# Last stage of a four-layer graph network: VectorE's copies, rows, low parts and additions ahead of the next group's softmax

## The chip, the cores and the metric

One core of one Trainium2 chip runs the kernel. The metric is the device time of one launch in microseconds; smaller is better. "us" is microseconds throughout, "ns" nanoseconds.

## What is computed

The input is x (128 graphs of 64 nodes with 384 features, float32) and a 0/1 adjacency matrix for each graph. Four layers follow each other, each in the form

```
h = max(layernorm(x), 0)
x = x + layer(h, adj, weights)
```

The change touches the last layer alone, an attention with 12 heads of 32 features:

```
q, k, v = h @ Wq.T, h @ Wk.T, h @ Wv.T + bv      # split into 12 heads
a = q k^T * 384**-0.5 + adj                       # a row that is all zero is masked out
a = softmax(a)
o = (a v) @ Wo.T + bo
```

## The kernel before

**Tiling.** The 8192 rows of x are 16 groups of 512 rows; a group is four tiles t = 0 to 3 of 128 rows (two graphs each). The kernel runs six stages one after the other over the 16 groups; the last (kind `att3`, `G.third` is true) is the attention above. Every matrix product with weights is made of three products of float32r parts (high by high, high by low, low by high), so that a `project` is 9 matmuls.

**Order of work.** Each engine runs its own queue in an order written out by hand, in functions `a_body(g, F, X)`. One call finishes group g, does the projections and the first half of the softmax of the next group F, and prepares the normalised and transposed input of the group after that, X. Engines wait for each other on semaphores that count finished steps; `after(engine, "name", group, k)` is such a wait. An engine works strictly in its written order. The last stage's groups take the branches of `third`.

**Steps by name** (t is a tile, half is half of the heads, c one of three feature chunks):

- TensorE (PE): `a_part(F, j)` j = 0 to 5 projects q and k (L672), j = 6 to 9 projects v of tile j - 6 (L675); `a_score(g, t)` makes the scores (L829); `a_turn_p(g, t, half)` transposes the probabilities (L840); `a_mix(g, t)` multiplies by v (L852); `a_out(g, t)` multiplies by Wo (L885); `a_turn(F, X, c)` transposes the normalised input (L660). Its body begins `a_turn_p(g,0,0)`, `part(0)`, `a_turn_p(g,0,1)`, `a_score(g,2)`, `part(1)`, `a_mix(g,0)`, `part(2)`, `a_turn_p(g,1,0)`, `part(3)`, `a_turn_p(g,1,1)`, `a_score(g,3)`, and ends `part(7)`, `a_mix(g,2)`, `turn_next(2)`, `a_turn_p(g,3,0)`, `part(8)`, `a_turn_p(g,3,1)`, `a_score(F,1)`, `a_out(g,2)`, `a_mix(g,3)`, `part(9)`, `a_out(g,3)`.
- VectorE (DVE): `a_soft(g, t)` scales the scores and adds the adjacency (three L1538) and takes the row maximum and the maximum of absolute values (L1544, L1546); `a_sums(g, t)` sums the exponentials and inverts (L1554 to L1558); `nat(t)`, that is `a_nat`, copies v out of PSUM with its bias (four L1505, "copies"); `low(c)`, that is `split_h`, makes the low part of X's input (L1376); `a_keep_o(g, t)` makes the low part of the mixed rows (L1566, "rows"); `a_add_x(g, t)` adds the layer's output to x (L1588, "additions"); `stats_of(X, half)` and `shift_of(X)` make the statistics of X's layer norm (L1350 to L1360, L1368). The body begins `stats_of(X,0)`, `a_sums(g,1)`, `stats_of(X,1)`, `a_soft(g,2)`, `shift_of(X)`, `a_keep_o(g,0)`.
- GpSimd (POOL): `a_shift(g, t)` subtracts the maximum (L526), `a_weigh(g, t)` multiplies by the inverse sum (L534), `a_add(g, t)` adds the output bias bo to x (L546, the semaphore `xb`, which `a_add_x` waits for).
- ScalarE (ACT): `a_exps(g, t)` the exponential (L1198); `turned(j)`, that is `a_keep`, q and k out of PSUM (L1191); `a_keep_p(g, t, half)` the transposed probabilities out of PSUM (L1205); `a_keep_o(g, t)` the high part of the mixed rows (L1212); `norms(t)` applies the layer norm (L1116); `tops(c)`, that is `take_h`, relu and the high part of X's input (L1124). The body begins `a_keep_p(g,0,0)`, `a_exps(g,1)`, `turned(0)`, `a_keep_p(g,0,1)`, `turned(1)`, `a_keep_o(g,0)`, `norms(0)`, `turned(2)`, `a_keep_p(g,1,0)`.

For a tile the softmax goes from engine to engine: `a_soft` (DVE), `a_shift` (POOL), `a_exps` (ACT), `a_sums` (DVE), `a_weigh` (POOL), `a_turn_p` (PE), `a_keep_p` (ACT), `a_mix` (PE).

The waits that the last stage's matmuls have ahead of them and that matter here: part 7 waits for `a_add_x(g,1)`, part 8 for `nat(1)`, part 9 for `nat(2)`, the next body's part 0 for `nat(3)`, `a_out(g,3)` for `a_keep_o(g,3)` and `a_add_x(g,2)`, `a_score(F,1)` for the three L1538 of `a_soft(F,0)`, `a_mix(F,0)` and `a_turn_p(F,1,1)` for the `a_keep_p` ahead of them.

Of the kernel before, what the change touches and what calls it, by code (L numbers as in the profile page):

```python
# [146 lines left out]
def graph_layers(nc, x_in, adj, adj_q, adj_t, w_all, v_all, v_cols, beta, masks, x_mid, z_mid, out):  # L147
# [5 lines left out]
    with ExitStack() as ctx:  # L153
# [119 lines left out]
        def settle(eng):  # L273

            eng.sem_inc(settled, 1)
# [183 lines left out]
        def _(pool):  # L459
# [78 lines left out]
            def a_add(g, t):  # L538

                x_t = x_ring[:, bass.ds(g.slot, 1), t].rearrange("p a f -> p (a f)")  # L540
                if t == 0:
                    pool.wait_ge(ld["x_in"].sem(g), ld["x_in"].at(g))
                    after(pool, "z", g, T - 1)
                if g.third:
                    settle(pool)
                    done(nc.gpsimd.tensor_tensor(x_t, x_t, rows(g)[:, 1], ALU.add), "xb")  # L546
                else:
                    after(pool, "o", g, t)
                    settle(pool)
                    done(nc.gpsimd.tensor_tensor(x_t, x_t, o_n[:, t % 2], ALU.add), "xr")  # L550

            def a_body(g, F, X):
                a_weigh(g, 1)
                if X:
                    norm_root(X)
                a_shift(g, 2)
                a_add(g, 0)
                a_weigh(g, 2)
                a_shift(g, 3)
                a_add(g, 1)  # L560
                a_weigh(g, 3)
                if F:
                    a_shift(F, 0)
                a_add(g, 2)
                if F:
                    a_weigh(F, 0)
                    a_shift(F, 1)
                a_add(g, 3)

            def c_attend(G):  # L570

# [530 lines left out]
        def _(act):  # L1102
# [105 lines left out]
            def a_keep_o(g, t):  # L1208
                if g.third:
                    after(act, "av", g, t)  # L1210
                    after(act, "y", g, t - 2)
                    done(nc.scalar.activation(o_hi[:, t % 2], ob[:, 0:H], ACT.Identity), "o")  # L1212

            def a_body(g, F, X):
                def turned(j):
                    if F:
                        a_keep(F, j)

                def norms(*ts):
                    if X:  # L1220
                        normed(X, *ts)

                def tops(c):
                    if X:
                        take_h(F, X, c)
                a_keep_p(g, 0, 0)
                a_exps(g, 1)
                turned(0)
                a_keep_p(g, 0, 1)
                turned(1)  # L1230
                a_keep_o(g, 0)
                norms(0)
                turned(2)
                a_keep_p(g, 1, 0)
                a_exps(g, 2)
                turned(3)
                a_keep_p(g, 1, 1)
                norms(1, 2)
                turned(4)
                a_keep_o(g, 1)  # L1240
                norms(3)
                turned(5)
                a_keep_p(g, 2, 0)
                tops(0)
                a_exps(g, 3)
                a_keep_p(g, 2, 1)
                tops(1)
                a_keep_o(g, 2)
                tops(2)
                a_keep_p(g, 3, 0)  # L1250
                if F:
                    a_exps(F, 0)
                a_keep_p(g, 3, 1)
                a_keep_o(g, 3)

            def c_exps(G):
                for t in range(T):
# [78 lines left out]
        def _(dve):  # L1336
# [189 lines left out]
            def a_soft(g, t):  # L1526

                b = t % 2
                third = g.third
                if t == 0 and third:  # L1530
                    dve.wait_ge(ld["adj_in"].sem(g), ld["adj_in"].at(g))
                bias = adjc if third else biasc
                after(dve, "s", g, t)
                after(dve, "tp", g, 2 * t - 3)
                if g.index == 0 and t == 0:
                    dve.wait_ge(st["xr"].sem, st["xr"].base[g.n])
                for c in range(C):
                    ins = nc.vector.scalar_tensor_tensor(  # L1538
                        out=s_sb[:, b, c * HC:(c + 1) * HC], in0=s_bank[:, :, c * S:(c + 1) * S],
                        scalar=SCALE3 if third else SCALE1,  # L1540
                        in1=bias[:, g.par, t].unsqueeze(1).to_broadcast([P, HC, S]), op0=ALU.mult, op1=ALU.add)
                done(ins, "stt")
                after(dve, "stt", g, t)
                done(nc.vector.tensor_reduce(mx[:, b], s_sb[:, b], AX.X, ALU.max), "mxr")  # L1544
                if third:
                    done(nc.vector.tensor_reduce(am[:, b], s_sb[:, b], AX.X, ALU.max,  # L1546
                                                 apply_absolute_value=True), "absr")

            def a_sums(g, t):

                b = t % 2
                if g.third:
                    after(dve, "ex", g, t)
                    done(nc.vector.tensor_reduce(sums[:, b], s_sb[:, b], AX.X, ALU.add), "sm")  # L1554
                    after(dve, "sm", g, t)
                    done(nc.vector.reciprocal(sums[:, b], sums[:, b]), "rc")
                    after(dve, "rc", g, t)
                    done(nc.vector.scalar_tensor_tensor(out=rinv[:, b], in0=am[:, b], scalar=0.0,  # L1558
                                                        in1=sums[:, b], op0=ALU.is_gt, op1=ALU.mult), "ri")

            def a_keep_o(g, t):

                b = t % 2
                if g.third:
                    after(dve, "o", g, t)
                    done(nc.vector.tensor_tensor(o_lo[:, b], ob[:, 0:H], o_hi[:, b].bitcast(F32),  # L1566
                                                 ALU.subtract), "olo")
                else:
                    mixed = ob[:, 0:PAIRS * (2 * HD + 2)].rearrange("p (i n) -> p i n", i=PAIRS)
                    after(dve, "av", g, t)  # L1570
                    done(nc.vector.reciprocal(rinv[:, b].rearrange("p (i e) -> p i e", e=2),
                                              mixed[:, :, 2 * HD:]), "ri")
                    after(dve, "ri", g, t)
                    after(dve, "xr", g, t - 2)
                    done(nc.vector.tensor_tensor(
                        heads(o_n[:, b]), mixed[:, :, 0:2 * HD].rearrange("p i (e d) -> p i e d", d=HD),
                        rinv[:, b].rearrange("p (i e) -> p i e", e=2).unsqueeze(3).to_broadcast(
                            [P, PAIRS, 2, HD]), ALU.mult), "o")

            def a_add_x(g, t):  # L1580

                if not g.third:
                    return
                x_t = x_ring[:, bass.ds(g.slot, 1), t].rearrange("p a f -> p (a f)")
                after(dve, "xb", g, t)
                after(dve, "y", g, t)
                src = bank_of(g + 1, Y_SLOT[t])[:, 0:H]
                done(nc.vector.tensor_tensor(x_t, src, x_t, ALU.add), "xr")  # L1588

            def a_body(g, F, X):  # L1590
                def low(c):
                    if X:
                        split_h(F, X, c)

                def nat(t):
                    if F:
                        a_nat(F, t)
                if X:
                    stats_of(X, 0)
                a_sums(g, 1)  # L1600
                if X:
                    stats_of(X, 1)
                a_soft(g, 2)
                if X:
                    shift_of(X)
                a_keep_o(g, 0)
                next_w(F, X, 0)
                a_sums(g, 2)
                a_soft(g, 3)
                a_add_x(g, 0)  # L1610
                if F:
                    a_bias(F)
                a_keep_o(g, 1)
                next_w(F, X, 1)
                low(0)
                nat(0)
                a_sums(g, 3)
                a_add_x(g, 1)
                low(1)
                if F:  # L1620
                    a_soft(F, 0)
                nat(1)
                a_keep_o(g, 2)
                low(2)
                if F:
                    a_sums(F, 0)
                nat(2)
                if F:
                    a_soft(F, 1)
                a_add_x(g, 2)  # L1630
                a_keep_o(g, 3)
                nat(3)
                a_add_x(g, 3)

            def c_nat(G, i):

# [269 lines left out]
```

## Time and profile before

| | us |
|---|---|
| median of 3 runs | 2906.34 |
| runs | 2903.7, 2906.34, 2906.69 |
| profiled execution, its own time | 2908.89 |
| its span, first to last instruction | 2907.1 |
| mean granted TensorE clock | 0.991 |

The trace is of one execution. Times in it count from the start of the span. The last stage fills the trace from about 2273 us to the end. Spans of VectorE and ScalarE instructions overlap the next one's start by up to 0.1 us, so that the step from one start to the next is a little less than the busy time.

### The profile page before, as it was taken

The page shows a single profiled execution, that of the slowest core. Times are in us where ns is not written, and L with a number is a line of the kernel's source. Part 1 is how long each engine was busy: PE and PEld are TensorE (multiplying, and loading weights), DVE is VectorE, ACT ScalarE, POOL GpSimd, SP SyncE. Part 2 cuts the span into 40 slices and gives each one's busy share as a digit, 9 for nine tenths or more (in the row PEclk, how much of TensorE's full clock was granted, in tenths as well). Part 3 has the DMA queues.
Part 4 walks back from the last instruction along what each step waited for, and adds up shares of the span by engine and source line. Part 5 has one row for each costly group of instructions (what it writes and reads, how often), then busy time and mean ns, then how long its engine had stood idle before and what let it go on. Part 6 is the DMA issues. An engine that isn't in the chain of part 4 may idle for free.

```text
span 2907.1 us, 64341 instructions
## 1 busy us (share of the span) xinstructions
PE 2761.9 (95%) x26048; PEld 2339.1 (80%) x26048; DVE 1950.7 (67%) x4550; ACT 1036.6 (36%) x1985; POOL 954.9 (33%) x874
## 2 busy tenths in 40 slices
PE   6999999999999999999999999999999899999997
PEld 5888887888877888887888888888887777877776
DVE  4554454555567767768777776777777777777775
ACT  2333433333334444443333332222223344444342
POOL 1222113444443333333111111344344344444443
PEclk9999999999999999999999999999999999999999
DMA  3222332333411211121221232223323101111101
GB/s 91 67 77 77 101 107 73 109 109 109 128 58 49 64 57 49 60 86 57 72 72 54 66 102 82 86 83 104 104 92 99 46 27 49 48 49 49 38 25 36
DMA packets 197320, 211.45 MB, mean 73 GB/s; under 512 B 72736, under 2 KB 197024, under 8 KB 197024
## 3 DMA queue, kind: packets, MB, share of 16 engines
q1 hardware_dynamic: 197024, 207.33, 23.2%
q8 instruction: 207, 3.39, 0.5%
q14 instruction: 89, 0.73, 0.1%
HBM read 131.80 MB, written 75.50 MB: 71 GB/s over the span
## 4 chain that ended last, share of the span: by engine, by line
PE 78%; DVE 12%; issue 5%; ACT 2%; POOL 2%; DMA 1%; SPq 0%; POOLq 0%; DVEq 0%; ACTq 0%
PE psum L675 31%; PE psum L672 28%; DVE v_x L1505 4%; PE psum L723 3%; PE psum L990 3%; PE psum L660 3%; PE psum L840 2%; PE psum L885 2%; PE psum L829 2%; DVE room L1538 2%; PE psum L975 2%; PE psum L739 2%; PE psum L861 1%; DVE room L1554 1%; DVE fast L1376 1%
## 5 line engine op out<-in xcount | busy, mean ns | idle before, releaser
L675 PE MATMUL psum<-fast 128*128 128x384 f32 x5760 | 1097.1, 342 | 56.4 <-DVE v_x L1505 34.7
L675 PEld LDWEIGHTS psum<-fast 128*128 128x128 f32 x5760 | 995.1, 189 | 117.9 <-DVE v_x L1505 45.9
L672 PE MATMUL psum<-fast 128*128 128x512 f32 x3456 | 861.1, 400 | 10.4 <-ACT room L1191 3.7
L672 PEld LDWEIGHTS psum<-fast 128*128 128x128 f32 x3456 | 637.5, 189 | 164.8 <-issue 25.1
L526 POOL TENSOR_TENSOR room<-room 128x768 f32<-128x768 f32 x128 | 188.8, 1475 | 415.0 <-DVE room L1544 259.6
L1645 DVE TENSOR_TENSOR room<-psum,rows 128x384 f32<-128x384 f32 x384 | 212.4, 553 | 134.1 <-PE psum L675 134.0
L1135 ACT ACTIVATE room<-psum 128x512 f32<-128x512 f32 x192 | 114.7, 597 | 391.7 <-PE psum L672 391.7
L660 PE MATMUL psum<-mask,z_sb 128*128 128x128 f32 x1152 | 178.0, 285 | 53.9 <-ACT z_sb L1116 22.6
L1116 ACT ACTIVATE z_sb<-x_ring,negb,rstd 128x384 f32<-128x384 f32 x256 | 167.8, 701 | 120.4 <-DVE negb L1368 120.3
L1505 DVE TENSOR_TENSOR v_x<-psum,rows 64x192 f32<-64x192 f32 x512 | 181.4, 354 | 28.8 <-PE psum L675 23.6
L660 PEld LDWEIGHTS psum<-mask,z_sb 128*128 128x128 f32 x1152 | 130.8, 143 | 84.6 <-issue 36.1
L1205 ACT ACTIVATE room<-psum 128x384 f32<-128x384 f32 x256 | 124.6, 487 | 188.8 <-PE psum L840 188.7
L476 POOL TENSOR_TENSOR rstd<-ve,halfs 128x4 f32<-128x4 f32 x64 | 65.2, 1019 | 339.4 <-DVE ve L1360 329.4
L534 POOL TENSOR_TENSOR room<-room 128x768 f32<-128x768 f32 x64 | 94.4, 1475 | 215.3 <-DVE room L1558 215.3
L1423 DVE TENSOR_TENSOR room<-psum,rows 128x384 f32<-128x384 f32 x128 | 70.8, 555 | 135.9 <-PE psum L675 135.9
L1414 DVE SCALAR_TENSOR_TENSOR x_ring<-room,x_ring 128x384 f32<-128x384 f32 x128 | 97.4, 794 | 89.8 <-POOL room L507 89.8
L505 POOL TENSOR_TENSOR room<-room,rows 128x384 f32<-128x384 f32 x128 | 137.4, 1074 | 55.3 <-ACT room L1155 39.0
L1383 DVE TENSOR_TENSOR fast<-room,fast 128x512 fp32r<-128x512 f32 x192 | 149.6, 779 | 6.6
L507 POOL TENSOR_TENSOR room<-room,rows 128x384 f32<-128x384 f32 x128 | 140.7, 1099 | 10.0
L1350 DVE BATCH_NORM_STATS2 stats<-x_ring 128x6 f32<-128x384 f32 x256 | 126.4, 546 | 16.2 <-DMA beta_sb<-beta 14.4
L840 PE MATMUL psum<-mask,room 128*128 128x128 f32 x768 | 128.1, 276 | 9.2 <-ACT room L1205 5.4
L578 POOL TENSOR_TENSOR room<-room,adjc 128x256 f32<-128x256 f32 x32 | 23.9, 746 | 331.4 <-ACT room L1262 331.4
(96 smaller groups left out, 3573.5 us busy)
## 6 DMA issues: line engine op xcount, KB each, us to landing
x_ring<-x_mid SPq DMA_DIRECT2D x64, 768.0 KB, 4.5
x_mid<-x_ring SPq DMA_DIRECT2D x48, 768.0 KB, 4.1
x_ring<-x_in SPq DMA_DIRECT2D x32, 768.0 KB, 4.6
z_mid<-x_ring SPq DMA_DIRECT2D x32, 768.0 KB, 4.1
z_sb<-z_mid SPq DMA_DIRECT2D x32, 768.0 KB, 6.4
out<-x_ring SPq DMA_DIRECT2D x16, 768.0 KB, 3.9
w_raw<-w_all SPq DMA_DIRECT2D x19, 576.0 KB, 7.1
adjc<-adj SPq DMA_DIRECT2D x64, 128.0 KB, 3.9
```

The costliest lines, as they stand in the source:

```text
L505: done(nc.gpsimd.tensor_tensor(y_t[:, t], y_t[:, t], rows(g)[:, r], ALU.mult), "m1")
L507: done(nc.gpsimd.tensor_tensor(y_t[:, t], y_t[:, t], rows(g)[:, r + 1], ALU.add), "m2")
L526: done(nc.gpsimd.tensor_tensor(s_sb[:, b], s_sb[:, b], mx[:, b].unsqueeze(2).to_broadcast([P, HEADS, S]), ALU.subtract), "sub")
L660: mm = nc.tensor.transpose(by_half[:, t // 2, t % 2] if X.kind == "gnn" else dst[:, t * P:(t + 1) * P], z_sb[:, t, c * P:(c + 1) * P], ident)
L672: mm = nc.tensor.matmul(dst, wpart[s_][:, c, c_out * P:(c_out + 1) * P], hpart[:, c, 0:GT], start=(k == 0), stop=(k == 3 * C - 1))
L675: mm = nc.tensor.matmul(dst[:, 0:H], hpart[:, c, row:row + P], wpart[s_][:, c, :], start=(k == 0), stop=(k == 3 * C - 1))
L840: mm = nc.tensor.transpose(tp[:, i * P:(i + 1) * P], s_sb[:, t % 2, u:u + 2].rearrange("p h k -> p (h k)"), ident)
L1116: done(nc.scalar.activation(z_sb[:, t], x_ring[:, bass.ds(g.slot, 1), t].rearrange("p a f -> p (a f)"), ACT.Identity, bias=negb[:, t:t + 1 ...
L1350: done(nc.vector.bn_stats(stats[:, t], x_ring[:, bass.ds(g.slot, 1), t].rearrange("p a f -> p (a f)")), "bn")
L1383: done(nc.vector.tensor_tensor(lo, src, hi.bitcast(F32), ALU.subtract), "lo")
L1505: ins = nc.vector.tensor_tensor(v_x[e * S:(e + 1) * S, t, a, :, e * HD:(e + 1) * HD], src[own, f].rearrange("p (i d) -> p i d", d=HD), row ...
L1645: done(nc.vector.tensor_tensor(lin3[m][:, t], bank_of(G, G_SLOT[i])[:, 0:H], rows(G)[:, m], ALU.add), "evac_n")
```

## The change

In the last stage only, four queues are reordered; no instruction is added, removed or resized. VectorE, from `nat(0)` to the end of the body:

| before | after |
|---|---|
| sums(g,3), add(g,1), low 1, soft(F,0), nat 1, keep_o(g,2), low 2, sums(F,0), nat 2, soft(F,1), add(g,2), keep_o(g,3), nat 3, add(g,3) | add(g,1), sums(g,3), low 1, nat 1, keep_o(g,2), low 2, soft(F,0), nat 2, add(g,2), keep_o(g,3), sums(F,0), nat 3, add(g,3), soft(F,1) |

GpSimd does the bias of tile 3 right behind that of tile 2, ahead of `a_weigh(F,0)` and `a_shift(F,1)`. ScalarE's `a_exps(F,0)` moves from between the two halves of `a_keep_p(g,3)` to behind `a_keep_o(g,3)`. The other attention stage keeps its order (the `else` branch spells it out without the steps that are empty there).

```
@@ GpSimd, a_body
                 a_add(g, 2)
+                if g.third:
+                    a_add(g, 3)
                 if F:
                     a_weigh(F, 0)
                     a_shift(F, 1)
-                a_add(g, 3)
+                if not g.third:
+                    a_add(g, 3)
@@ ScalarE, a_body
                 a_keep_p(g, 3, 0)
-                if F:
+                if F and not g.third:
                     a_exps(F, 0)
                 a_keep_p(g, 3, 1)
                 a_keep_o(g, 3)
+                if F and g.third:
+                    a_exps(F, 0)
@@ VectorE, a_body, behind low(0) and nat(0)
-                a_sums(g, 3)
-                a_add_x(g, 1)
-                low(1)
-                if F:
-                    a_soft(F, 0)
-                nat(1)
-                a_keep_o(g, 2)
-                low(2)
-                if F:
-                    a_sums(F, 0)
-                nat(2)
-                if F:
-                    a_soft(F, 1)
-                a_add_x(g, 2)
-                a_keep_o(g, 3)
-                nat(3)
-                a_add_x(g, 3)
+                if g.third:
+                    a_add_x(g, 1)
+                    a_sums(g, 3)
+                    low(1)
+                    nat(1)
+                    a_keep_o(g, 2)
+                    low(2)
+                    if F:
+                        a_soft(F, 0)
+                    nat(2)
+                    a_add_x(g, 2)
+                    a_keep_o(g, 3)
+                    if F:
+                        a_sums(F, 0)
+                    nat(3)
+                    a_add_x(g, 3)
+                    if F:
+                        a_soft(F, 1)
+                else:
...
```

## Rows read from the trace of the kernel before

**Rows 1.** The page: busy time of each engine, share of the span, instructions

```profile
PE 2761.9 (95%) x26048; PEld 2339.1 (80%) x26048; DVE 1950.7 (67%) x4550; ACT 1036.6 (36%) x1985; POOL 954.9 (33%) x874
```

**Rows 2.** Timeline, PE: start us, us, instruction, idle before it and releaser

```profile
2568.00 0.49 PE L840 MATMUL psum<-mask,room 128*128 128x128 f32 x3
...
2578.78 1.83 PE L885 MATMUL psum<-fast 128*128 128x384 f32 x9
...
2582.30 1.84 PE L675 MATMUL psum<-fast 128*128 128x384 f32 x9 [0.54 <-DVE x_ring L1588]
...
2584.91 0.66 PE L660 MATMUL psum<-mask,z_sb 128*128 128x128 f32 x4
...
2587.11 1.86 PE L675 MATMUL psum<-fast 128*128 128x384 f32 x9 [1.21 <-DVE v_x L1505]
...
2594.96 1.83 PE L885 MATMUL psum<-fast 128*128 128x384 f32 x9 [0.58 <-DVE fast L1566]
2596.63 0.49 PE L840 MATMUL psum<-mask,room 128*128 128x128 f32 x3
...
2602.45 0.92 PE L852 MATMUL psum<-room,v_x 128*64 128x64 f32 x24
...
2834.36 1.83 PE L885 MATMUL psum<-fast 128*128 128x384 f32 x9 [0.58 <-DVE fast L1566]
```

**Rows 3.** Timeline, DVE, end of the same body

```profile
2582.76 1.08 DVE L1538 SCALAR_TENSOR_TENSOR room<-psum,adjc 128x256 f32<-128x256 f32 x3
...
2587.56 0.68 DVE L1376 SCALAR_TENSOR_TENSOR fast<-psum,fast 128x512 fp32r<-128x512 f32 x1
2588.21 0.95 DVE L1554 TENSOR_REDUCE room<-room 128x12 f32<-128x768 f32 x1
...
2589.55 1.46 DVE L1505 TENSOR_TENSOR v_x<-psum,rows 64x192 f32<-64x192 f32 x4
...
2593.89 0.55 DVE L1588 TENSOR_TENSOR x_ring<-psum,x_ring 128x384 f32<-128x384 f32 x1
...
2594.82 1.45 DVE L1505 TENSOR_TENSOR v_x<-psum,rows 64x192 f32<-64x192 f32 x4
```

**Rows 4.** Timeline, POOL, the same stretch: shift, bias, weigh

```profile
2585.82 1.47 POOL L526 TENSOR_TENSOR room<-room 128x768 f32<-128x768 f32 x1 [2.62 <-DVE room L1546]
2587.25 1.02 POOL L546 TENSOR_TENSOR x_ring<-x_ring,rows 128x384 f32<-128x384 f32 x1
2589.71 1.47 POOL L534 TENSOR_TENSOR room<-room 128x768 f32<-128x768 f32 x1 [1.44 <-DVE room L1558]
```

**Rows 5.** Timeline, ACT: end of that body, head of the next

```profile
2585.61 0.60 ACT L1124 ACTIVATE fast<-psum 128x512 fp32r<-128x512 f32 x1
...
2587.33 0.85 ACT L1198 ACTIVATE room<-room 128x768 f32<-128x768 f32 x1 [0.75 <-POOL room L526]
...
2599.24 0.60 ACT L1191 ACTIVATE room<-psum 128x512 f32<-128x512 f32 x1 [0.86 <-PE psum L672]
2599.74 0.48 ACT L1205 ACTIVATE room<-psum 128x384 f32<-128x384 f32 x1
```

**Rows 6.** Timeline, DVE and ACT, head of the second body (sums, soft, norm)

```profile
2319.11 0.95 DVE L1554 TENSOR_REDUCE room<-room 128x12 f32<-128x768 f32 x1
...
2322.14 1.09 DVE L1538 SCALAR_TENSOR_TENSOR room<-psum,adjc 128x256 f32<-128x256 f32 x3
...
2325.29 0.71 ACT L1116 ACTIVATE z_sb<-x_ring,negb,rstd 128x384 f32<-128x384 f32 x1 [0.68 <-DVE negb L1368]
```

**Rows 7.** Timeline, PE and DVE, last body

```profile
2889.14 1.83 PE L885 MATMUL psum<-fast 128*128 128x384 f32 x9 [0.55 <-DVE fast L1566]
...
2890.70 0.95 DVE L1554 TENSOR_REDUCE room<-room 128x12 f32<-128x768 f32 x1 [1.60 <-ACT room L1198]
```

**Rows 8.** Windows, last body: us; busy (instructions) of PE, PEld, DVE, ACT, POOL; clock; DMA

```profile
2876.40:2880.10 3.70, 2.10 (x75) 1.73 (x75) 2.89 (x7) 1.56 (x3) 1.47 (x1) 1.00 0.60 217
...
2881.30:2885.60 4.30, 4.30 (x62) 3.60 (x62) 2.17 (x7) 1.22 (x2) 2.65 (x3) 0.61 0.00 0
```

More of the change, by code:

```diff
@@ L1616, in a_body @@
                 nat(0)
-                a_sums(g, 3)
-                a_add_x(g, 1)
-                low(1)
-                if F:
-                    a_soft(F, 0)
-                nat(1)
-                a_keep_o(g, 2)
-                low(2)
-                if F:
-                    a_sums(F, 0)
-                nat(2)
-                if F:
-                    a_soft(F, 1)
-                a_add_x(g, 2)
-                a_keep_o(g, 3)
-                nat(3)
-                a_add_x(g, 3)
+                if g.third:
[17 more added lines that the diff above has]
+                else:
+                    low(1)
+                    if F:
+                        a_soft(F, 0)
+                    nat(1)
+                    a_keep_o(g, 2)
+                    low(2)
+                    nat(2)
+                    if F:
+                        a_soft(F, 1)
+                    a_keep_o(g, 3)
+                    nat(3)
             def c_nat(G, i):
```

## Prediction

> **What bounds the kernel now.** I read the page first: the matmuls fill 95% of the span, no other engine comes near [rows 1]. So only idle time of TensorE can be won or lost, and the question is where it idles in the last stage. The timeline of one body answers that, engine by engine. TensorE idles three times in a body: 0.54 us ahead of part 7, until the addition to x of tile 1 is done; 1.21 us ahead of part 8, until the copy of v of tile 1 is done; 0.58 us ahead of the last output product, until the low part of row 3 is done [rows 2]. All three are released by VectorE, and all three come from its order there: the addition stands behind the sums, the copy behind a whole softmax step, the row behind another. The sum, 2.33 us, is all that a new order can win in a body. The bodies repeat to the hundredth: the last output product comes at 2594.96 and, six bodies on, at 2834.36 [rows 2], so a body lasts 239.40 / 6 = 39.90 us. The reader should also note what does not wait: the transpose at 2596.63 that opens the next body and the mixing product at 2602.45 start without a wait [rows 2]. Both are fed by the next group's softmax, which the old order does early.
>
> **The change part by part.** No work is added. I walk one body in its new order with the starts and steps of the rows; a step is the time from a start to the next start on that engine.
>
> *What is won.* The addition of tile 1 goes ahead of the sums. Its product ends at 2578.78 + 1.83 = 2580.61, so with 0.1 of signal and its 0.55 it is done at about 2581.3 [rows 2, 3]. Part 7 then starts without its 0.54, at 2581.76, and ends at 2583.60. VectorE copies v of tile 1 from 2583.65 to about 2585.1. Part 8 could start at 2587.11 - 1.21 - 0.54 = 2585.36, so its 1.21 goes too. By then TensorE is 1.75 ahead.
>
> *Where the next softmax goes.* Its first step (`a_soft(F,0)`) now stands behind low part 2. That low part needs the third transpose, now at 2584.91 [rows 2], which comes 0.54 earlier, at 2584.37. ScalarE's copy starts 0.70 behind it (2585.61 - 2584.91) and takes 0.60 [rows 2, 5]: the low part starts at 2585.71, the softmax 0.65 later (2588.21 - 2587.56 [rows 3]), at 2586.36, against 2582.76 before. Matmuls that wait for its first part, `a_score(F,1)`, are ready a part's 1.86 and a transposition's 0.3 behind 2585.36, at about 2587.5 [rows 2], when that part (1.08) is just done: about nothing lost.
>
> *GpSimd's bias gets a new place in time.* GpSimd's queue still holds the bias of tile 2 behind `a_shift(F,0)`, which waits for that softmax. The shift starts 3.06 after the softmax (2585.82 - 2582.76 [rows 3, 4]), at 2589.42; the bias 1.43 later (2587.25 - 2585.82), at 2590.85, done 1.02 later at 2591.87 [rows 4]. VectorE is through with the softmax step 0.2 ahead of the shift's start, at 2589.2, and with the copy of v that follows (1.46 and a gap of 0.03 [rows 3]) at 2590.7, so a wait of 1.2 arises on VectorE where there was none, and behind it stand all its later steps. Moving the bias of tile 3 forward delays the weighing by nothing, since the sums come later still.
>
> *VectorE's end of the body.* The addition at 2591.9; it and the row take 0.93 (2594.82 - 2593.89), the sums 1.34 (2589.55 - 2588.21), the copy of v 1.49, the addition half of the 0.93 [rows 3]. So sums(F,0) at 2592.83, nat 3 at 2594.17, the last addition at 2595.66, and `a_soft(F,1)` at 2596.13; before it came right behind nat 2, at 2589.55 + 1.49 = 2591.04. It is 5.1 late. The row of tile 3 is done at 2592.92, and the last output product starts at 2592.97 where TensorE would have been ready at 2585.36 + (2594.96 - 0.58 - 2587.11) = 2592.63: a wait of 0.3 instead of 0.58. At this point TensorE leads by 1.99.
>
> *The next body's head pays.* First, the opening transpose needs `a_weigh(F,0)`: it starts 1.50 behind sums(F,0) (2589.71 - 2588.21) and takes 1.47 [rows 3, 4], so it ends at 2595.80, where TensorE is ready at 2592.97 + 1.67 = 2594.64. Wait 1.2; the transpose starts at 2595.85, a lead of 0.78 over 2596.63. Second, the mixing product needs ScalarE's `a_keep_p(F,0,1)`, and this stands in its queue behind `a_exps(F,1)`. Shift at 2596.13 + 3.06 = 2599.19; exponential 1.51 later (2587.33 - 2585.82), at 2600.70, for 0.85 [rows 4, 5], until 2601.55; then the copy of q or k (step 0.50) and the 0.48 [rows 5]: 2602.5. TensorE would be there at 2595.85 + 5.82 = 2601.67 (2602.45 - 2596.63 [rows 2]). Wait 0.8: the lead is gone. Third, the layer norm. sums(F,1) waits for that exponential until 2601.59 (before: 2319.11 seven bodies on, 2598.41). From sums to soft(F,2) it is 3.03, with the second half of the statistics between; from there to the first `norms` 3.15 [rows 6]: 2607.77. ScalarE has `norms(0)` ahead of `turned(2)` and `a_keep_p(F,1,0)`: 0.71 + 0.50 + 0.48, until 2609.4 [rows 5, 6]. The transpose `a_turn_p(F,1,1)` waits for this; it stood at 2568.00 + 39.90 = 2607.90 [rows 2], and TensorE is ready for it then. So it starts at 2609.4: **1.5 us late**. Behind it nothing else is late: VectorE, which is idle for a third of the span [rows 1], catches up ahead of `nat(0)`, and the walk can begin again at `nat(0)`, all of it 1.5 later.
>
> **The sum.** The norm exists only where a group X is left: 13 bodies follow a new end and have one, 13 x 1.5 = 19.5 us. The 15th body has no norm; only the first two waits remain and they eat the lead: 0. The last body has no projections, so its softmax chain is bare and follows its own sums(F,1), which are 3.15 late in a full body (2601.59 - 2598.41), 2.6 to 3.15 here where low parts are missing: 2.7. There the sums of tile 3 also come behind the addition of tile 1, which can't start before 2889.14 + 1.83 + 0.1 = 2891.1, and takes a step of 0.47: 2891.55 instead of 2890.70 [rows 7], 0.85 more in the last chain. Together 19.5 + 2.7 + 0.85 = 23 us. The profiled execution took 2908.89 (its span 2907.1 and 1.8 around it), so it would take 2932; the median of the runs is 2.5 lower, 2906.34, and I forecast 2929. The bounds: some fifteen handovers each read to 0.1 us leave 1.0 to 2.0 for the body, and the last body 2 to 4.5, which gives 2921 to 2937 for this case alone.
>
> **The clock, weighed.** In the last body TensorE was busy 2.10 of 3.70 us at clock 1.00, and a few us later a stretch of 4.30 us ran at a granted 0.61, that is mostly at the lower of its two levels, 1.2 instead of 2.4 GHz [rows 8]. Within full bodies, with waits up to 1.21, no fall shows. The new order puts waits of 0.3, 1.2, 0.8 and 1.5 within 17 us, 3.8 of 17. I put the cost at nothing, nearest to the full bodies' rows; the upper bound is a low stretch in each of 13 bodies. The Trainium skill, TensorE: Matmul & The Clock Gate, "A second HAM failure mode: psum-queue depth-cycling", says that frequent short idles between groups of matmuls can make the clock swing between its levels. By that rule a body would lose more than the waits themselves; by the row of the full bodies it would not.
>
> **Rivals.** *The clock swings*: 4.30 us at 0.61 hold 4.30 x 0.61 = 2.6 us of work at full speed, so 1.7 lost, 13 times 22 us: 2951. For it speaks the last body; against it, that here TensorE stays 78% busy, not 57%. It decides if any body's windows show less than 1.00. *Only the lead is lost*: if the norm reaches ScalarE 1.5 earlier than I read (the addition of tile 2 not waiting for the bias would give 1.2 of it), a body ends even and only the last one pays its 3.5: 2910. Against it: each link is in the written order. *Faster*: the leads stay. For that `a_soft(F,1)` would have to be done so early that neither the exponential nor the norm holds ScalarE, that is 2.3 earlier (1.5 + 0.78) than in my walk; then the lead of 0.78 at the opening transpose stays in each of 15 bodies, 12 us, less the 0.85 of the last: 2895. For it speaks that three real waits vanish, against it that VectorE's steps behind 2585.7 are back to back and add up to what I wrote. That the waits named at parts 7 and 8 stay is hardly possible.
>
> **How the numbers follow.** My case 0.73, the swinging clock 0.09, only the lead lost 0.10, faster 0.08. The predicted time is 2929. The range reaches from 2914, which leaves out the faster case and most of the even one, to 2944, which leaves out most of the clock's. A difference under 0.2%, 5.8 us, can't be told from none here. Slower 0.83; within 0.2% 0.09, which is the even case; faster 0.08.
>
> **What would show it.** In the profile after: part 7 and part 8 without idle time; the opening L840 waiting about 1.2 for POOL L534; L852 of tile 0 waiting about 0.8 for ACT L1205; the second L840 of tile 1 waiting about 1.5 for ACT L1205; VectorE waiting about 1.2 for POOL L546 ahead of L1588; bodies of 41.4 us. Wrong would be: bodies under 39.9, or ScalarE's L1116 not later against its body. What could make me wrong is a link that I take as serial and that isn't, a missed wait elsewhere in the ring, or the clock.

## The result

The changed kernel takes 2929.34 us (median of 4 runs, 2927.93 to 2932.19) against 2906.52 for the kernel before beside it: a ratio of 1.0081, 95% interval 1.0065 to 1.0097. It is slower, by 0.65 to 0.97%. The forecast was 2929, its range 2914 to 2944. The profiled execution took 2932.19, where the working had 2932; its span is 2930.4, 23.3 longer than before.

**The page after.** The busy times have hardly moved [rows 1], as no work is added. TensorE's is 6.2 us longer (2768.1 against 2761.9): 4.7 of them lie in two stretches where its clock is lower than before, which come up below. The rest of the loss is idle time.

```profile
PE 2768.1 (94%) x26048; PEld 2339.7 (80%) x26048; DVE 1950.3 (67%) x4550; ACT 1030.0 (35%) x1985; POOL 954.6 (33%) x874
```

**TensorE in one body after** (timeline: start us, us, instruction, idle before it and releaser). It answers to [rows 2]; lines have moved, L672 is now L675, L675 L678, L840 L843, L852 L855, L885 L888.

```profile
2591.20 1.83 PE L678 MATMUL psum<-fast 128*128 128x384 f32 x9
...
2594.59 1.83 PE L678 MATMUL psum<-fast 128*128 128x384 f32 x9
...
2602.37 1.86 PE L888 MATMUL psum<-fast 128*128 128x384 f32 x9 [0.34 <-DVE fast L1571]
2605.25 0.55 PE L843 MATMUL psum<-mask,room 128*128 128x128 f32 x3 [1.02 <-POOL room L534]
...
2611.87 0.92 PE L855 MATMUL psum<-room,v_x 128*64 128x64 f32 x24 [0.68 <-ACT room L1208]
...
2618.78 0.55 PE L843 MATMUL psum<-mask,room 128*128 128x128 f32 x3 [1.32 <-ACT room L1208]
...
2643.70 1.86 PE L888 MATMUL psum<-fast 128*128 128x384 f32 x9 [0.34 <-DVE fast L1571]
```

The first two lines are parts 7 and 8: their waits of 0.54 and 1.21 are gone. The third is the last output product, with 0.34 instead of 0.58. Below it stand waits at three places that before had none: 1.02 for GpSimd's weighing, 0.68 and 1.32 for ScalarE's copies of the probabilities. A body is the distance of the two L888 with a wait: 2643.70 - 2602.37 = 41.33 us, 1.43 more than the 39.90 of before.

**The engines that TensorE waits for, in the same body after** (timelines of DVE, POOL and ACT). They answer to [rows 3 to 5].

```profile
2595.75 1.08 DVE L1543 SCALAR_TENSOR_TENSOR room<-psum,adjc 128x256 f32<-128x256 f32 x3
...
2601.30 0.56 DVE L1593 TENSOR_TENSOR x_ring<-psum,x_ring 128x384 f32<-128x384 f32 x1 [1.25 <-POOL x_ring L546]
...
2605.53 1.08 DVE L1543 SCALAR_TENSOR_TENSOR room<-psum,adjc 128x256 f32<-128x256 f32 x3
...
2610.99 0.95 DVE L1559 TENSOR_REDUCE room<-room 128x12 f32<-128x768 f32 x1 [1.61 <-ACT room L1201]
```

```profile
2598.81 1.47 POOL L526 TENSOR_TENSOR room<-room 128x768 f32<-128x768 f32 x1 [5.14 <-DVE room L1551]
2600.24 1.99 POOL L546 TENSOR_TENSOR x_ring<-x_ring,rows 128x384 f32<-128x384 f32 x2
...
2608.60 1.48 POOL L526 TENSOR_TENSOR room<-room 128x768 f32<-128x768 f32 x1 [3.40 <-DVE room L1551]
```

```profile
2610.11 0.85 ACT L1201 ACTIVATE room<-room 128x768 f32<-128x768 f32 x1 [3.78 <-POOL room L526]
2610.86 0.58 ACT L1194 ACTIVATE room<-psum 128x512 f32<-128x512 f32 x1
2611.34 0.48 ACT L1208 ACTIVATE room<-psum 128x384 f32<-128x384 f32 x1
...
2617.16 0.71 ACT L1119 ACTIVATE z_sb<-x_ring,negb,rstd 128x384 f32<-128x384 f32 x1 [3.83 <-DVE negb L1373]
2617.77 0.57 ACT L1194 ACTIVATE room<-psum 128x512 f32<-128x512 f32 x1
2618.25 0.48 ACT L1208 ACTIVATE room<-psum 128x384 f32<-128x384 f32 x1
```

Read it from the top: soft(F,0) at 2595.75; its shift on GpSimd at 2598.81, and the biases right behind it, so that VectorE waits 1.25 for the first of them; soft(F,1) at 2605.53, its shift at 2608.60, its exponential at 2610.11. Behind this exponential stand, in ScalarE's queue, a projection's copy and the probabilities that the mixing product of 2611.87 needs; behind the norm at 2617.16, which comes out of the same late softmax by way of VectorE's sums and statistics, those that the transpose of 2618.78 needs.

**Where the 23.3 us of the span are.** The marks are the starts of the last output product of a body, as in [rows 2].

| stretch | before | after | difference |
|---|---|---|---|
| start to the mark of body 1 | 2315.66 | 2310.86 | -4.80 |
| 13 bodies | 518.70 | 540.01 | +21.31 |
| 15th body | 39.30 | 38.76 | -0.54 |
| mark of the 15th to the end | 33.44 | 40.77 | +7.33 |

Of the first, 2.1 is the lead that TensorE wins in its first new end and has not yet lost. The other 2.7 are scatter ahead of it: the first output product of body 1 starts at 2289.81 before and at 2287.11 after, and from there to the mark it is 25.85 and 23.75. Of the 13 bodies 18.6 are 13 times 1.43. Three bodies, the 4th, 10th and 13th behind the first mark, are 0.24 to 0.36 longer than the others. The 7th is 1.84 longer: 0.32 of the same kind, and 1.52 for a fall of TensorE's clock.

```profile
2575.90:2582.50 6.60, 6.57 (x69) 5.55 (x69) 4.63 (x9) 2.77 (x5) 3.69 (x4) 0.74 0.01 2
...
2889.60:2926.40 36.80, 23.97 (x263) 19.61 (x261) 19.66 (x40) 8.06 (x15) 14.15 (x11) 0.72 0.06 23
```

These are windows after, with the granted clock as the third number from the end: the one fall within a body, and the last body, at 0.72 in the mean.

**The 0.24 to 0.36 come from VectorE.** In these four bodies it stands still for that much longer than in the others next to one group of instructions, which forms the mean and variance of the layer norm, and TensorE's wait at the transpose is 1.56 to 1.67 instead of 1.32. The first two lines are of an ordinary and of the 4th body after, the third is of the same body of the kernel before:

```profile
2404.64 0.38 DVE L1362 BATCH_NORM_AGGREGATE mv<-stats 128x2 f32<-128x6 f32 x4 [0.17 <-DVE stats L1355]
2446.33 0.38 DVE L1362 BATCH_NORM_AGGREGATE mv<-stats 128x2 f32<-128x6 f32 x4 [0.53 <-DVE stats L1355]
2441.69 0.38 DVE L1357 BATCH_NORM_AGGREGATE mv<-stats 128x2 f32<-128x6 f32 x4 [0.53 <-DVE stats L1350]
```

The kernel before has the same pauses in the same four bodies, and there they cost nothing: all 13 bodies last 39.90. The change has put this step of VectorE on the chain that TensorE waits for. Why VectorE pauses there, no run shows.

### The profile page after: what moved, and what is told of

Same layout as the page of the kernel before. It is cut to its first block, busy times and chain, and to the rows that moved or that the text cites. A ratio compares the mean times of both kernels' runs of the same rounds, so it can differ in the third digit from the quotient of the medians.

```text
span 2930.4 us, 64341 instructions
## 1 busy us (share of the span) xinstructions
PE 2768.1 (94%) x26048; PEld 2339.7 (80%) x26048; DVE 1950.3 (67%) x4550; ACT 1030.0 (35%) x1985; POOL 954.6 (33%) x874
## 4 chain that ended last, share of the span: by engine, by line
PE 74%; DVE 13%; issue 6%; POOL 3%; ACT 3%; DMA 1%; SPq 0%; POOLq 0%; DVEq 0%; ACTq 0%
PE psum L678 31%; PE psum L675 23%; DVE v_x L1510 3%; PE psum L726 3%; PE psum L663 3%; PE psum L993 3%; DVE room L1543 2%; PE psum L888 2%; PE psum L832 2%; PE psum L843 2%; PE psum L978 2%; PE psum L742 2%; DVE room L1551 1%; PE psum L864 1%; POOL room L526 1%
## 5 line engine op out<-in xcount | busy, mean ns | idle before, releaser
L678 PE MATMUL psum<-fast 128*128 128x384 f32 x5760 | 1097.8, 343 | 31.2 <-DVE v_x L1510 18.0
L678 PEld LDWEIGHTS psum<-fast 128*128 128x128 f32 x5760 | 995.7, 189 | 88.8 <-DVE v_x L1510 25.8
L675 PE MATMUL psum<-fast 128*128 128x512 f32 x3456 | 859.1, 399 | 9.2 <-ACT room L1194 3.7
L675 PEld LDWEIGHTS psum<-fast 128*128 128x128 f32 x3456 | 636.8, 189 | 163.1 <-issue 24.1
L1208 ACT ACTIVATE room<-psum 128x384 f32<-128x384 f32 x256 | 124.7, 487 | 198.0 <-PE psum L843 198.0
L843 PE MATMUL psum<-mask,room 128*128 128x128 f32 x768 | 130.5, 279 | 43.1 <-ACT room L1208 23.7
L843 PEld LDWEIGHTS psum<-mask,room 128*128 128x128 f32 x768 | 95.9, 142 | 73.0 <-ACT room L1208 30.8
```

Source lines behind the costliest of these rows:

```text
L675: mm = nc.tensor.matmul(dst, wpart[s_][:, c, c_out * P:(c_out + 1) * P], hpart[:, c, 0:GT], start=(k == 0), stop=(k == 3 * C - 1))
L678: mm = nc.tensor.matmul(dst[:, 0:H], hpart[:, c, row:row + P], wpart[s_][:, c, :], start=(k == 0), stop=(k == 3 * C - 1))
L843: mm = nc.tensor.transpose(tp[:, i * P:(i + 1) * P], s_sb[:, t % 2, u:u + 2].rearrange("p h k -> p (h k)"), ident)
```

## The experiments

All times are medians, each with its ratio to the kernel before on the same chip and the 95% interval. "before" or "after" behind a run's name is the kernel that the edit is made on, "after" the changed one. "Body" is the commonest distance of two marks. The intervals of e1 and e2 reach into the change's own (1.0065 to 1.0097); what they win is read from the body.

| run | us | ratio (interval) | body |
|---|---|---|---|
| e1, after: bias first | 2920.32 | 1.0055 (1.0040 to 1.0070) | 40.76 |
| e2, after: ScalarE's head | 2925.01 | 1.0068 (1.0053 to 1.0083) | 40.94 |
| e3, after: both | 2915.66 | 1.0035 (1.0022 to 1.0048) | 40.30 |
| e4, before: soft(F,1) last | 2938.26 | 1.0118 (1.0101 to 1.0135) | 41.83 |
| e5, after: whole head fitted | 2892.62 | 0.9955 (0.9941 to 0.9968) | 38.41 |
| e6, before: the same head | 2909.14 | 1.0014 (1.0005 to 1.0023) | 39.90 |
| e7, before: addition first | 2920.63 | 1.0053 (1.0040 to 1.0067) | 40.8 to 41.1 |
| e8, e5 with the old end of stage | 2887.73 | 0.9940 (0.9927 to 0.9952) | 38.40 |
| e9, e8 with the last addition back | 2885.28 | 0.9935 (0.9922 to 0.9947) | 38.41 |
| e10, before: addition and copy first | 2958.72 | 1.0185 (1.0170 to 1.0201) | 42.25 or 43.8 |

**e1: GpSimd's bias ahead of the shift.** On the changed kernel, in the last stage:

```
+                if g.third:
+                    a_add(g, 2)
+                    a_add(g, 3)
                 if F:
                     a_shift(F, 0)
-                a_add(g, 2)
-                if g.third:
-                    a_add(g, 3)
```

> The changed kernel, with GpSimd's biases of tiles 2 and 3 ahead of the shift of the next softmax. Theory (the loss is a chain from VectorE's late soft(F,1) to ScalarE at the next head): VectorE's wait of 1.25 us for GpSimd's bias (L546) ahead of the addition of tile 2 goes; the row of tile 3 then waits for ScalarE's L1215 until 2600.85 instead of starting at 2601.77, and the sums for the exponential until 2601.58 instead of 2602.24, so soft(F,1) comes 0.66 earlier and a body falls from 41.33 to 40.7. Over 14 bodies 9 us: 2920. Rival (the end of the body is paid by TensorE alone, GpSimd's bias is harmless): 2929 as before this edit.

2920.32, and a body of 40.76. VectorE's wait for L546 is gone; in its place stand two short ones for ScalarE. soft(F,1) now starts 9.16 us behind soft(F,0) instead of 9.78, so the edit gives the 0.6 that was expected, not the 1.25 of the wait removed:

```profile
2631.74 0.56 DVE L1573 TENSOR_TENSOR fast<-psum,fast 128x384 fp32r<-128x384 f32 x1 [0.24 <-ACT fast L1217]
2632.47 0.95 DVE L1561 TENSOR_REDUCE room<-room 128x12 f32<-128x768 f32 x1 [0.17 <-ACT room L1203]
```

The rival, that the bias does no harm, falls: with it the body would have stayed at 41.33.

**e2 and e3: ScalarE's head.** On the changed kernel (e2) and on e1 (e3), in the last stage:

```
                 a_keep_p(g, 0, 0)
-                a_exps(g, 1)
                 turned(0)
                 a_keep_p(g, 0, 1)
+                a_exps(g, 1)
...
-                norms(0)
                 turned(2)
                 a_keep_p(g, 1, 0)
+                norms(0)
                 a_exps(g, 2)
```

> The changed kernel, with ScalarE's head reordered in the last stage: the exponential of tile 1 behind the copy of the second half of tile 0's probabilities, and the norm of tile 0 of X behind the copy of tile 1's first half. Theory (the waits of 0.68 at the first mix and 1.32 at the transpose of tile 1 come from these two places in ScalarE's queue, and behind them VectorE's softmax chain is as late): both waits go, 2.0 us, but a wait for keep(3) of 0.35 at part 4 and one of about 1.2 at part 5 for the addition of tile 0 arise, because sums, soft(F,3) and that addition keep their times. A body falls by 0.4 only, to 40.9: 5 us over 13 bodies, 2924. Rival A (ScalarE's queue is the whole price): 2.0 a body, 26 us, 2903. Rival B (the queue is not the cause): 2929.

> Both edits of the two runs before it on the changed kernel. Theory: the chain from soft(F,1) starts 0.66 earlier and the wait at part 5 for the addition of tile 0 falls with it, so the gains add: 1.06 a body, 40.3, 2915. Rival (ScalarE's queue is the whole price): 2.0 and more a body, 2900 or less. Rival (the gains don't add): the better one alone, 2920.

2925.01 and 2915.66. Bodies of 40.94 and 40.30, as expected to 0.05. In e3 the timeline of TensorE shows the two waits for ScalarE's L1208 gone and where they went:

```profile
2611.69 2.34 PE L677 MATMUL psum<-fast 128*128 128x512 f32 x9 [0.47 <-ACT room L1196]
...
2615.97 2.34 PE L677 MATMUL psum<-fast 128*128 128x512 f32 x9 [1.10 <-DVE x_ring L1601]
...
2637.26 0.55 PE L845 MATMUL psum<-mask,room 128*128 128x128 f32 x3 [1.01 <-POOL room L534]
```

Parts 4 and 5 now wait for a copy of ScalarE and for the addition of tile 0 by VectorE. So ScalarE's queue is where the late softmax is paid first, not the only place: with it cleared, the rest of the lateness is paid 3 and 8 us behind that transpose. The rivals of both runs fall, and the gains of e1 and e2 add.

**e4: the late soft(F,1) alone.** On the kernel before, with GpSimd's bias of tile 3 moved as in the change:

```
                 nat(2)
-                if F:
-                    a_soft(F, 1)
                 a_add_x(g, 2)
                 a_keep_o(g, 3)
                 nat(3)
                 a_add_x(g, 3)
+                if F:
+                    a_soft(F, 1)
```

> The kernel before, with one part of the change: soft(F,1) goes from behind nat(2) to the very end of VectorE's body, and GpSimd's bias of tile 3 ahead of shift(F,1), without which the two would wait for each other. Nothing else moves, so the waits ahead of parts 7 and 8 (0.54 and 1.21) stay. Theory (the late soft(F,1) alone makes the loss): the wait of 0.58 ahead of the last output product goes, soft(F,1) starts about 5.7 later than before, the transpose of tile 1 about 2.2 later, a body 42.1, and with the last body's 3 us: 2938, above the whole change. Rival (the late first softmax, soft(F,0), is what costs): the body stays near 39.9 or falls by up to 0.58, 2898 to 2910.

2938.26, a body of 41.83 (42.1 expected). Parts 7 and 8 keep their waits, and the two waits for ScalarE are there without the rest of the change (the 1.61 is of a body with VectorE's pause; without one it is 1.29 to 1.33):

```profile
2573.83 0.92 PE L855 MATMUL psum<-room,v_x 128*64 128x64 f32 x24 [1.20 <-ACT room L1208]
2581.05 0.55 PE L843 MATMUL psum<-mask,room 128*128 128x128 f32 x3 [1.61 <-ACT room L1208]
2595.40 1.84 PE L678 MATMUL psum<-fast 128*128 128x384 f32 x9 [0.54 <-DVE x_ring L1591]
2600.21 1.85 PE L678 MATMUL psum<-fast 128*128 128x384 f32 x9 [1.21 <-DVE v_x L1508]
```

This one move costs more than the whole change; the rest of the change wins a part of it back.

**e5: the head fitted to the new end.** e3, with:

```
@@ VectorE
-                a_soft(g, 3)
                 a_add_x(g, 0)
+                a_soft(g, 3)
@@ ScalarE, last stage
                 norms(0)
+                turned(3)
                 a_exps(g, 2)
-                turned(3)
```

> The changed kernel with both edits (bias first, ScalarE's head), and two more: VectorE's addition of tile 0 ahead of soft(g,3), and ScalarE's keep(3) ahead of the exponential of tile 2. In the run with both edits TensorE waits in a body 1.01 for the weighing at the opening transpose, 0.47 for keep(3) at part 4 and 1.10 for the addition of tile 0 at part 5. Theory: the last two are pure order and go, the first stays; a body falls from 40.29 to 38.7, under the 39.90 of before, 13 bodies 20 us less than 2915.7: 2895, and the new order of the end is worth having once the head is fitted to it. Rival: the same chain shows up at the next place (the transposes for the tile 2, low 0), so that the body stays at 40.3 or falls by the 0.47 alone: 2910 to 2916.

2892.62, ratio 0.9955: faster than before. Of all waits of TensorE in ten bodies one kind is left, but for a single one of 0.2 (view of the waits: us in total, times, longest):

```profile
PE psum L845 <- POOL room L534: 10.1, 10, 1.0
PE psum L890 <- DVE fast L1581: 0.2, 1, 0.2
```

**e6: the same head on the kernel before** (e5's edits and e2's, without the new end and without e1).

> The kernel before with the same edits of the head alone (ScalarE's exponential, norm and keep(3), VectorE's addition of tile 0 ahead of soft(g,3)), its end as it was. Theory: TensorE has no wait at the head of before, so there is nothing to win; the body stays 39.90, 2905. Rival (the head's order is a gain by itself and the gain of the run beside it has nothing to do with the change): 1.5 us a body less, 2885.

2909.14, with 39.90 a body as expected. It is 3.8 slower all the same, and its interval leaves out 1. The place is the last body, 36.60 from the mark of the 15th to the end instead of 33.44. Of these 3.2, 1.15 are there already at the sums of tile 1, since ScalarE's exponential stands behind a copy; the rest comes up at VectorE's soft(g,3), which stands behind an addition that waits 1.49 for its product. A bare chain has nothing to hide that. The head's edits are worth nothing alone, and the new end is a loss alone; together they win. (e1's move of the bias is left out here; in ten bodies of the kernel before VectorE never waits for L546.)

**e7: the addition ahead of the sums, alone**, on the kernel before (`a_add_x(g, 1)` one line up, ahead of `a_sums(g, 3)`).

> The kernel before, with one part of the change: the addition of tile 1 ahead of the sums of tile 3. Theory (VectorE is the chain of the end of the body in before, from nat 0 to the row of tile 3, without idle time): the addition must wait for its product until 2580.72, and VectorE stands idle for 0.5 us that it now works; the wait ahead of part 7 goes, but parts 8 and the last output product start 0.5 later, the body is 40.4: 2912. Rival (each of the three waits is a loss for itself, and the one at part 7 is won): 0.54 a body less, 2897.

2920.63 instead of 2912: the sign is the theory's, the size is not. The timeline and windows of TensorE show why:

```profile
2590.52 2.85 PE L675 MATMUL psum<-fast 128*128 128x384 f32 x9 [2.19 <-DVE v_x L1505]
```

```profile
2587.00:2590.50 3.50, 1.33 (x23) 1.02 (x17) 3.39 (x8) 1.47 (x3) 1.47 (x2) 1.00 0.00 0
2590.50:2594.80 4.30, 4.28 (x61) 3.79 (x61) 3.82 (x9) 1.33 (x2) 2.65 (x3) 0.60 0.00 0
```

The wait won at part 7 went to part 8, which waits 2.19 instead of 1.21. After this wait TensorE's granted clock is 0.60 for some 4.3 us, mostly its lower level: part 8 takes 2.85 here instead of 1.86, and 2.04 to 3.01 in all 13 bodies. Expected was a body of 40.4, without a fall of the clock; the 0.4 to 0.7 above that I put down to the clock, which no run separates.

**e8 and e9: the end of the stage.** e8 is e5 with the old order of VectorE and the old place of ScalarE's `a_exps(F, 0)` wherever there is no X; e9 is e8 with `a_add_x(g, 0)` behind `a_soft(g, 3)` where there is no F either.

> The kernel of the fitted head, with the order of before for VectorE and for the exponential in the last two bodies, where no group X is left. Theory (the last body of the changed kernel pays for the late soft(F,1) and for the sums of tile 3 behind the addition with a bare chain, and with a lower TensorE clock): 3.5 to 5 us come back, 2891. Rival (the end of the stage is even): 2895.

> The kernel of the run e8 with the addition of tile 0 back behind soft(g,3) in the very last body, which has no next group. In the run with the head's edits on the kernel before, the last body was 3.2 us longer than in before, since there soft(g,3) waits behind that addition for its product. Theory: the same 3 us are in e8: 2884.5. Rival (the last body is bound elsewhere now): 2887.7.

2887.73 and 2885.28. The intervals of e5, e8 and e9 overlap from one to the next, so their sizes are read in the profiles: from the mark of the 15th body to the end 41.41 in e5, 36.53 in e8, 33.06 in e9; the 15th body itself 37.90, 40.42 and 40.42. e8 wins 4.88 - 2.52 = 2.4 us there, less than the 3.5 expected, because the old order makes the 15th body longer; e9 wins 3.5, where 3 were expected. e9 is 19.3 us faster than before and 44 faster than the change.

**e10: the two moves that take away the waits at parts 7 and 8**, on the kernel before: `a_add_x(g, 1)` ahead of `a_sums(g, 3)`, and `nat(1)` ahead of `a_soft(F, 0)`.

> The kernel before, with the two moves that take away the waits at parts 7 and 8 and nothing else: the addition of tile 1 ahead of the sums, the copy of v of tile 1 ahead of soft(F,0). soft(F,1), the sums and the row of tile 3 keep their order. Theory (VectorE's chain to the row of tile 3 is the bound of the body, and the softmax's round trip over GpSimd and ScalarE now stands in it): soft(F,0) starts at 2585.1 instead of 2582.76, VectorE waits 1.5 for the exponential ahead of sums(F,0), the last output product starts 2.3 later, the body is 42.2: 2937, a little more if the clock falls in the longer waits. Rival (the two waits are won and the late soft(F,1) alone makes the loss of the change): 1.7 us a body less, 2881.

2958.72, the slowest of all. Both waits are gone. Later ones, on TensorE and VectorE, are new or longer, these among them:

```profile
2611.28 1.81 PE L885 MATMUL psum<-fast 128*128 128x384 f32 x9 [1.23 <-DVE fast L1376]
...
2615.46 1.86 PE L675 MATMUL psum<-fast 128*128 128x384 f32 x9 [1.52 <-DVE v_x L1505]
2619.35 2.15 PE L885 MATMUL psum<-fast 128*128 128x384 f32 x9 [2.04 <-DVE fast L1566]
```

```profile
2609.99 0.55 DVE L1566 TENSOR_TENSOR fast<-psum,fast 128x384 fp32r<-128x384 f32 x1
2610.45 0.68 DVE L1376 SCALAR_TENSOR_TENSOR fast<-psum,fast 128x512 fp32r<-128x512 f32 x1
2612.61 0.95 DVE L1554 TENSOR_REDUCE room<-room 128x12 f32<-128x768 f32 x1 [1.47 <-ACT room L1198]
```

VectorE waits 1.47 for the round trip of soft(F,0) over GpSimd and ScalarE, as expected (1.5), and the row of tile 3 stands behind that. Five of 13 bodies last 42.25 or a little less, the 42.2 of the theory; eight last 43.8, and a window over such a body has a mean clock of 0.96. The miss of 22 us is for the larger part these eight times 1.55, 12 us; the 15th body, which also holds a fall of the clock, is 4.2 longer than before. The change itself, which moves the sums down as well, has bodies of 41.33; that this is what spares it the wait of 1.47 is my reading, and no run moves the sums alone.

## Why the prediction was right

- **What is won.** Forecast: parts 7 and 8 without a wait, 0.3 left at the last output product, a lead of 1.99. Measured: no wait, no wait, 0.34, a lead of 2.10 in the first body.
- **GpSimd's bias behind the late shift.** Forecast a wait of 1.2 on VectorE; measured 1.25, and e1 shows it worth 0.6 a body.
- **The opening transpose** waits 1.02 for the weighing (forecast 1.2), **the mixing product** 0.68 (0.8), **the transpose of tile 1** 1.32 (1.5). The first two take the lead away, the third makes the loss. e4 shows the cause alone, the late soft(F,1), and e2 the two places in ScalarE's queue.
- **"Nothing else is late"** behind that transpose held in the changed kernel. It was only just so: once ScalarE's queue was cleared (e2), part 5 waited 1.1 for the addition of tile 0.
- **The body**: 1.5 forecast, 1.43 measured, 13 of them 18.6 instead of 19.5. The small excess comes from steps taken at full busy time where instructions on ScalarE overlap by 0.1.
- **The last body.** Between the marks, the forecast was 2.7 + 0.85, and the leads of the first and the 15th body (2.0 and 0.5), which are given back here: 6.1. Measured 7.33. The other 1.2 stand beside a clock of 0.72 in the last body, where 0.88 was granted before; TensorE waits there 3.74 in one piece for the exponential in ScalarE's queue, as this line of the timeline after shows, and the product behind runs slow:

```profile
2898.63 1.55 PE L855 MATMUL psum<-room,v_x 128*64 128x64 f32 x24 [3.74 <-ACT room L1208]
```

- **The clock.** I put it at nothing within the bodies. It fell in one of 13, behind a wait of 1.64, and cost 1.52 us; so the term is small, not zero. In the 4th and 10th body it did not fall behind waits of 1.67 and 1.60.
- **The total is luck in part.** The sum was 23 us and the spans differ by 23.3, but the terms are less exact than that. The 13 bodies lost 21.3 where 19.5 stood: 0.9 less by the body's size, then 2.7 more by VectorE's pauses, which the working did not have, and the one fall of the clock. The last body lost 1.2 more than the working gives. Some 2.7 us of scatter ahead of the reordered work, in the other direction, took these 3.0 back in the profiled pair. The medians, 22.8 apart, agree with the sum as well; how their difference splits into these terms no profile shows.
- **The rivals.** "The clock swings" has its own sign, a body whose window shows less than 1.00, in one body of 13 (0.96), and not its price of 22 us. "Faster" and "only the lead is lost" did not come about. e5 shows under what condition the first holds: with the head in another order, a body is 38.41.

What stays open is why VectorE pauses in four of the 13 bodies. The pauses stand at the same places in the kernel before and in all ten runs; they lengthen the body in the changed kernel and in e1 to e5, e8 and e9 (by 0.1 to 0.4), and not in the kernel before and e6.

## What to carry to other kernels

A step that is moved down a queue to let others pass has to be followed around the whole ring, over each engine that carries it and each instruction queued behind it there, until it meets the same step of the next round: here three true waits of 2.3 us were cut to 0.3, and 3.0 came up where no wait had been, released by other engines and 3 to 16 us behind the last output product. It also puts steps on the chain that had slack before: VectorE's pauses of 0.2 to 0.4 cost nothing in the old order and lengthened four bodies in the new one. A reordering is worth judging only together with the order of those who receive it: the same end of the body costs 0.8% with the old head and wins 0.5% with a fitted one, while the fitted head alone wins nothing. A wait that is removed gives back only as much as the next releaser is earlier (1.25 gave 0.6 in e1, 2.0 gave 0.4 in e2).

## What the runs showed of the hardware

TensorE's clock reacts to how the same idle time is laid out. Waits of 0.34, 1.02, 0.68 and 1.32 (up to 1.67 in four bodies) left it at its upper level in 12 of 13 bodies; the one fall came behind a wait of 1.64. In e4 it fell once in 13 as well, behind 1.65. One wait of 2.19, in a body whose idle time is about as long as before's in sum, made it fall in all 13 bodies of e7, to a mean of 0.60 to 0.67 over 4.3 us in windows over seven of them. Waits of 1.23, 1.52 and 2.04 within 10 us did so in eight of 13 in e10. By the theory of e7 (2912), 8.6 of its loss of 15.3 us are the clock's.

The Trainium skill, TensorE: Matmul & The Clock Gate, "A second HAM failure mode: psum-queue depth-cycling", says of another kernel that frequent short idles between groups of matmuls make the clock go to and fro between its levels. It does so in e7 and e10, but in e7 behind a single wait in each body of 40.9 us; in the changed kernel, with four waits in a body, it fell once in 13.

VectorE pauses for 0.2 to 0.4 us more than usual next to the same instructions (L1357, BATCH_NORM_AGGREGATE) in the same four of 13 bodies in every kernel here. Part of it the profile puts down to nothing that it shows ("issue"); the cause is open.
